# The first of eight groups of a fused attention and feed-forward kernel: where the weights are transferred to, and in what order they are split

**Profile.** One profiled execution on the slowest core, in us unless ns is written; L12 is line 12 of the kernel. 1 busy time (PEld: TensorE's weight loads), 2 busy tenths in 40 slices (PEclk: granted clock), 3 DMA queues, 4 the chain that ended last, 5 costly groups with the idle time before them and its releaser, 6 DMA issues.

```text
span 411.9 us, 6464 instructions
## 1 busy us (share of the span) xinstructions
PE 373.2 (91%) x2212; PEld 327.9 (80%) x2212; DVE 291.7 (71%) x505; ACT 151.6 (37%) x275; POOL 163.9 (40%) x138
## 2 busy tenths in 40 slices
PE   2776758999999999999999999999999999978896
PEld 1566656988898888897898889888989789877685
DVE  1796884589756985699649985697569854985343
ACT  3643514324523352433432452245233434233300
POOL 6536790139411860169014931196107701530000
PEclk9979957999999999999999999999999999989999
DMA  8453210310242014300341024102420035001301
GB/s 271 137 176 106 76 51 28 102 53 1 102 116 66 0 51 130 99 0 25 102 113 40 0 102 118 60 0 73 125 82 0 25 114 144 0 0 36 119 2 51
DMA packets 23934, 29.82 MB, mean 72 GB/s; under 512 B 2544, under 2 KB 12784, under 8 KB 23920
## 3 DMA queue, kind: packets, MB, share of 16 engines
q1 hardware_dynamic: 23360, 28.31, 22.2%
q10 hardware_dynamic: 560, 1.32, 0.9%
HBM read 19.13 MB, written 8.39 MB: 67 GB/s over the span
## 4 chain that ended last, share of the span: by engine, by line
PE 58%; DVE 25%; issue 5%; ACT 3%; DMA 3%; POOL 2%; SPq 2%; ACTq 0%; DVEq 0%; POOLq 0%
PE rows L358 8%; PE rows L360 7%; PE rows L359 7%; PE feat L358 6%; PE feat L360 6%; PE feat L359 6%; DVE soft L1058 4%; DVE ssum L1068 4%; PE aux L358 3%; DVE smx L1063 3%; PE aux L360 3%; PE aux L359 3%; PE feat L410 2%; DMA keep<-in_keep 2%; DVE o_h L1048 2%
## 5 line engine op out<-in xcount | busy, mean ns | idle before, releaser
L863 POOL TENSOR_TENSOR soft<-soft,smx 128x512 f32<-128x512 f32 x32 | 34.1, 1065 | 87.9 <-DVE smx L1063 87.1
L850 POOL TENSOR_TENSOR vdiag<-tmp,keep 128x1024 fp32r<-128x1024 f32 x8 | 16.1, 2008 | 98.5 <-DVE tmp L1032 98.5
L874 POOL TENSOR_TENSOR soft<-soft,srec 128x512 f32<-128x512 f32 x32 | 36.2, 1134 | 2.3 <-DVE srec L1070 2.2
L649 ACT ACTIVATE soft<-soft 128x512 f32<-128x512 f32 x32 | 20.1, 628 | 45.7 <-POOL soft L863 45.7
L358 PE MATMUL feat<-c_y,wd 128*128 128x256 f32 x128 | 36.9, 288 | 0.0
L360 PE MATMUL feat<-c_y,wq 128*128 128x256 f32 x128 | 36.2, 283 | 0.0
L358 PE MATMUL feat<-c_y,wq 128*128 128x256 f32 x128 | 36.1, 282 | 0.0
L359 PE MATMUL feat<-c_y,wd 128*128 128x256 f32 x128 | 36.1, 282 | 0.0
L359 PE MATMUL feat<-c_y,wq 128*128 128x256 f32 x128 | 36.0, 281 | 0.0
L360 PE MATMUL feat<-c_y,wd 128*128 128x256 f32 x128 | 35.9, 280 | 0.0
L613 ACT ACTIVATE probsT<-soft 128x512 fp32r<-128x512 f32 x32 | 20.1, 628 | 32.6 <-DVE soft L1081 32.6
(11 more groups left out here) (203 smaller groups left out, 1143.1 us busy)
## 6 DMA issues: line engine op xcount, KB each, us to landing
xin<-swap SPq DMA_DIRECT2D x16, 256.0 KB, 2.8
xin<-in_x SPq DMA_DIRECT2D x7, 512.0 KB, 3.4
x<-in_x SPq DMA_DIRECT2D x14, 256.0 KB, 2.6
swap<-x SPq DMA_DIRECT2D x14, 256.0 KB, 2.3
out<-x SPq DMA_DIRECT2D x14, 256.0 KB, 2.0
kdiag<-soft SPq DMA_DIRECT2D x64, 32.0 KB, 2.0
staging<-in_wq SPq DMA_DIRECT2D x3, 256.0 KB, 8.0
staging<-in_wo SPq DMA_DIRECT2D x3, 256.0 KB, 2.4
```

The lines of the kernel that those rows point to most:

```text
L649: act.activation(soft[:, p % 3, :], soft[:, p % 3, :], ACT.Exp).then_inc(s_exp, 1)
L850: pool.tensor_tensor(vdiag[:, :, :, 0].rearrange("p s b c d -> p (s b) c d"), vnat.rearrange("p (n e) -> p n e", e=2 * HD)[:, :, HD:2 * HD ...
L863: pool.tensor_tensor(s, s, smx[:, p, :].unsqueeze(2).to_broadcast((P, 2 * HC, SEQ)), ALU.subtract).then_inc(s_sub, 1)
L874: pool.tensor_tensor(s, s, srec[:, p, :].unsqueeze(2).to_broadcast((P, 2 * HC, SEQ)), ALU.mult).then_inc(s_norm, 1)
```

**Old kernel.**

- time, median of 3 runs: 415.81 us (413.96 to 415.96)
- profiled execution, its own time: 413.72 us
- its span: 411.9 us
- mean granted TensorE clock: 0.966 of full speed
- busy: TensorE matmul / VectorE / ScalarE / GpSimd: 91% / 71% / 37% / 40% of the span
- share of the last chain: TensorE / VectorE / issue / ScalarE / DMA: 58% / 25% / 5% / 3% / 3%
- moved by DMA: 29.82 MB

**Computes.**

```python
# a small network makes mixing weights per batch, which mix the 32 tokens
h = gelu(gelu(cond @ W0 + b0) @ W1 + b1)
att = softmax(h @ W2 + b2)                              # 64 x 8
c1 = einsum('boi,bih->boh', einsum('bk,koi->boi', att, weight), x) + (att @ bias_k)[:, :, None]
# attention on c1: 32 heads of 16, one shared key and value head, ALiBi, causal
q = (c1 @ Wq).reshape(64, 32, 32, 16); k, v = split(c1 @ Wkv, 2)
attn = softmax(mask(einsum('bqhd,bkd->bhqk', q, k) * scale + alibi))
x = x + einsum('bhqk,bkd->bqhd', attn, v).reshape(64, 32, 512) @ Wo
# grouped convolution along the 512 axis (9 taps), with a context term
y = conv1d(x, conv_weight, groups=4) + (cond @ c_weight.T)[:, :, None] + fside
# feed-forward: a base matrix and 8 experts of rank 64, weighed by a softmax
coeffs = softmax((y.mean(1) @ Wq2.T) @ keys.T / sqrt(128))
x = x + y @ W_org.T + einsum('be,bser,ero->bso', coeffs, einsum('bsi,eir->bser', y, down), up)
```

**Modification.**

- Each weight gets a fixed place, and its raw fp32 form is transferred straight into the half that the low part will fill: the low part is written over it. There are no staging slots. A weight comes in two transfers of 512 KB in place of four of 256 KB, and none of them waits for a slot.
- The inputs of the small network are the first 338 columns of `start` and come in a transfer of their own; the rest of `start` is a second one. On the ScalarE queue `keep` is transferred before `kvc`.
- ScalarE does both GELUs, then a one-element Exp (its table is loaded there), then the Exp of the network's softmax and the split of `x`, and only then the splits of `kvc` and of `wq`. VectorE splits no weight before the small network's chain is through, and it builds `mixd` of the first group, which GpSimd did.
- TensorE computes the expert matrix behind `queries`, no longer ahead of the network's selection matmul, and the `warm` matmuls are placed anew.
- The low parts of `wq` and `wo` are VectorE's; those of `wd`, `worg` and `wu` are GpSimd's. Eight of the latter (`wd` 3, `worg`, `wu`) move behind the first group's softmax, into GpSimd's program for group 1; the waits of ScalarE and VectorE for `wu` at the end of the first group fall away.

```diff
-START = dict(sel=128, qmask=16, condT=64, w0=128, w1=128, w2=8, b0=1, b1=1, b2=8, bank_bias=128, bank_w=256, kdiag=8,
+START = dict(condT=64, w0=128, w1=128, w2=8, b0=1, b1=1, b2=8, sel=128, qmask=16, bank_bias=128, bank_w=256, kdiag=8,
              cwT=128, fside=1)
...
 WEIGHTS = ["wq", "wo", "wd", "worg", "wu"]
+MLP_N = START_AT["sel"][0]
+SBUF_END = 229344
+W_BYTES = 2 * PH * DIM * 4
...
-        W = {n: sb(n, [P, 2, PH, DIM], F32R) for n in WEIGHTS}
+        W, raw = {}, {}
+        for i, n in enumerate(WEIGHTS):
+            at = SBUF_END - (i + 1) * W_BYTES
+            W[n] = nc.alloc_sbuf_tensor_at(n, [P, 2, PH, DIM], F32R, offset=at)
+            raw[n] = nc.alloc_sbuf_tensor_at(f"{n}_raw", [P, PH, DIM], F32, offset=at + W_BYTES // 2)
...
-        NW = len(WEIGHTS) * PH
-        SLOT = [n % 5 for n in range(NW)]
-        SLOT[17:20] = [5, 6, 2]
-        X1_FREE = 15
-
-        LAST_LO = 17
-
-        def stage(n):
-            u = SLOT[n]
-            return staging[:, u, :] if u < 3 else x1[:, u - 3, :] if u < 5 else tmp[:, u - 5, :]
-
-        def uses(n):
-
-            before = [m for m in range(n) if SLOT[m] == SLOT[n]]
-            return len(before) + 1, (before[-1] if before else None)
...
-            sp.dma_start(start[:, 0:START_N], start_d).then_inc(start_in, 16)
-
-            def load_weight(n):
-                before = uses(n)[1]
-                if before is not None:
-                    sp.wait_ge(w_hi, before + 1)
-                    sp.wait_ge(w_lo, before + 1)
-                name, c = WEIGHTS[n // PH], n % PH
-                sp.dma_start(stage(n), w_d[name][:, c * DIM:(c + 1) * DIM]).then_inc(stage_in[SLOT[n]], 16)
+            sp.dma_start(start[:, 0:MLP_N], start_d[:, 0:MLP_N]).then_inc(mlp_in, 16)
+            sp.dma_start(start[:, MLP_N:START_N], start_d[:, MLP_N:START_N]).then_inc(rest_in, 16)
+
+            def load_weight(name):
+                for k in range(2):
+                    cols = slice(2 * k * DIM, 2 * (k + 1) * DIM)
+                    sp.dma_start(raw[name][:, 2 * k:2 * k + 2, :].rearrange("p a b -> p (a b)"), w_d[name][:, cols])\
+                      .then_inc(w_in[name][k], 16)
...
-            for n in range(7):
-                load_weight(n)
+            load_weight("wq")
+            load_weight("wo")
             sp.wait_ge(x_hi, 1)
             sp.wait_ge(x_lo, NQ)
             load_x(1)
-            for n in range(7, 14):
-                load_weight(n)
+            load_weight("wd")
             sp.wait_ge(zeroed, 3)
             for h in range(HC):
                 spread_k(0, h)
-            for n in range(14, 17):
-                load_weight(n)
-            sp.wait_ge(mix_red, 2)
-            for n in range(17, NW):
-                load_weight(n)
-            sp.wait_ge(w_hi, X1_FREE)
-            sp.wait_ge(w_lo, X1_FREE)
+            load_weight("worg")
+            load_weight("wu")
             for q in range(NQ):
                 load_x1(0, q)
...
-            pe.wait_ge(start_in, 16)
+            pe.wait_ge(mlp_in, 16)
             pe.matmul(small[:, 0:BATCH], st("w0"), st("condT"), start=True, stop=True).then_inc(mlp_mm, 1)
-            pe.matmul(sc[0][:, 0:BATCH], st("cwT"), st("condT"), start=True, stop=True).then_inc(ctx_mm, 1)
             pe.wait_ge(mlp_act, 1)
             pe.matmul(small[:, 0:BATCH], st("w1"), hmlp[:, 0, :], start=True, stop=True).then_inc(mlp_mm, 1)
             pe.wait_ge(mlp_act, 2)
             pe.matmul(small[0:BATCH, 0:MIX], hmlp[:, 1, :], st("w2"), start=True, stop=True).then_inc(mlp_mm, 1)
-
-
-            pe.wait_ge(keep_in, 16)
-            for t in range(PH):
-                mm = pe.matmul(row[0][:, t * EXPERTS:(t + 1) * EXPERTS], kp("wq2")[:, t * P:(t + 1) * P], kp("keysT"),
-                               start=True, stop=True)
-            mm.then_inc(expert_mm, 1)
-            warm(4)
-
-
+            pe.wait_ge(rest_in, 16)
+            pe.matmul(sc[0][:, 0:BATCH], st("cwT"), st("condT"), start=True, stop=True).then_inc(ctx_mm, 1)
             pe.wait_ge(mixs_dve, 7)
             pe.matmul(small[:, 0:NB4 * MIX], st("sel")[0:BATCH, :], diag_att[0:BATCH, :],
                       start=True, stop=True).then_inc(mlp_mm, 1)
-            warm(2)
+            pe.wait_ge(keep_in, 16)
+            warm(6)
+
+            def experts():
...
+                    if isinstance(g, int) and g == 0 and q == 0:
+                        agg()
...
 
-            agg()
             mix(0)
+            warm(2)
             c1_transpose(0)
+            warm(4)
             kv(0)
             queries(0)
+            experts()
 
             pe.wait_ge(zeroed, 3)
             pe.wait_ge(agg_done, 1)
...
             act.dma_start(xin[:].rearrange("p (q c) -> p q c", q=NQ), x_g[:, 0]).then_inc(x_in, 16)
+            act.dma_start(keep[:], keep_d).then_inc(keep_in, 16)
             act.dma_start(tmp[:, 0, :], kvc_d).then_inc(kvc_in, 16)
-            act.dma_start(keep[:], keep_d).then_inc(keep_in, 16)
-
-            def split_weight(n):
-                act.wait_ge(stage_in[SLOT[n]], 16 * uses(n)[0])
-                copy(W[WEIGHTS[n // PH]][:, HI, n % PH, :], stage(n)).then_inc(w_hi, 1)
+
+            def split_weight(name, c):
+                act.wait_ge(w_in[name][c // 2], 16)
+                copy(W[name][:, HI, c, :], raw[name][:, c, :]).then_inc(w_hi[name], 1)
...
             act.wait_ge(mlp_mm, 1)
             act.activation(hmlp[:, 0, :], small[:, 0:BATCH], ACT.Gelu, bias=st("b0")).then_inc(mlp_act, 1)
+            act.wait_ge(mlp_mm, 2)
+            act.activation(hmlp[:, 1, :], small[:, 0:BATCH], ACT.Gelu, bias=st("b1")).then_inc(mlp_act, 1)
+            act.activation(co[:, 3, 0:1], st("b0"), ACT.Exp)
+            act.wait_ge(mixs_dve, 3)
+            act.activation(mixs[0:BATCH, 8:8 + MIX], mixs[0:BATCH, 0:MIX], ACT.Exp).then_inc(mixs_exp, 1)
+            x_split(0)
             act.wait_ge(kvc_in, 16)
             copy(wkv[:, HI], kv_in.unsqueeze(2).to_broadcast((P, PH, 4, 2 * HD)))
             copy(wconv[:, HI].rearrange("p a b -> p (a b)"), tmp[:, 0, 128:512]).then_inc(kvc_hi, 1)
-            act.wait_ge(mlp_mm, 2)
-            act.activation(hmlp[:, 1, :], small[:, 0:BATCH], ACT.Gelu, bias=st("b1")).then_inc(mlp_act, 1)
-            split_weight(0)
-            split_weight(1)
-            x_split(0)
-            split_weight(2)
-            act.wait_ge(mixs_dve, 3)
-            act.activation(mixs[0:BATCH, 8:8 + MIX], mixs[0:BATCH, 0:MIX], ACT.Exp).then_inc(mixs_exp, 1)
-            for n in range(3, 6):
-                split_weight(n)
-            x_split(1)
-            split_weight(6)
+            for c in range(PH):
+                split_weight("wq", c)
             act.wait_ge(agg_done, 1)
             act.wait_ge(kvc_lo, 1)
             c1_bias(0)
             c1_split(0)
-            for n in range(7, 10):
-                split_weight(n)
...
+            split_weight("wo", 0)
+            split_weight("wo", 1)
+            x_split(1)
             kv_split(0)
-            split_weight(10)
+            split_weight("wo", 2)
+            split_weight("wo", 3)
             q_split(0, 0)
-            split_weight(11)
+            split_weight("wd", 0)
+            split_weight("wd", 1)
+            split_weight("wd", 2)
             q_split(0, 1)
-            for n in range(12, 17):
-                split_weight(n)
+            split_weight("wd", 3)
+            split_weight("worg", 0)
             exp(0, 0)
-            split_weight(18)
+            split_weight("worg", 1)
             exp(0, 1)
+            split_weight("worg", 2)
             exp(0, 2)
-            split_weight(17)
+            split_weight("worg", 3)
             probs_split(0, 0)
-            split_weight(19)
+            split_weight("wu", 0)
             probs_split(0, 1)
             exp(0, 3)
+            split_weight("wu", 1)
             probs_split(0, 2)
+            split_weight("wu", 2)
             probs_split(0, 3)
-            act.wait_ge(wu_lo, NW - LAST_LO)
+            split_weight("wu", 3)
...
+            def split_weight(name, c):
+                pool.wait_ge(w_hi[name], c + 1)
+                lo_of(W[name][:, LO, c, :], raw[name][:, c, :], W[name][:, HI, c, :]).then_inc(w_lo[name], 1)
...
+            x_split(0, 0)
+            x_split(0, 1)
             pool.wait_ge(kvc_hi, 1)
             lo_of(wkv[:, LO], kv_in.unsqueeze(2).to_broadcast((P, PH, 4, 2 * HD)), wkv[:, HI])
             lo_of(wconv[:, LO].rearrange("p a b -> p (a b)"), tmp[:, 0, 128:512],
                   wconv[:, HI].rearrange("p a b -> p (a b)")).then_inc(kvc_lo, 1)
-            x_split(0, 0)
-            x_split(0, 1)
-
             pool.wait_ge(keep_in, 16)
-            mix_diag(0)
+            pool.wait_ge(mix_prod, 1)
+            mix_product(1, staging[:, 0, :])
             x_split(1, 0)
             x_split(1, 1)
...
             v_spread(0)
-            pool.wait_ge(kv_lo, 1)
-            mix_product(1, tmp[:, 0, :])
```

(138 more changed lines are left out.)

**Forecast.** Up to about 61 us one chain through all engines bounds the first group, then TensorE the loops. Gains of 7, 1 and 3.38 us, about 11.4, less 1.5 given back, make minus 10 us: 405.8 us, range 402 to 410.

**After the run.** The edit saved 3.0% of the run time.

The changed kernel takes 402.72 us (median of 4 runs, 402.04 to 403.36) against 414.88 us (413.7 to 415.96): 12.2 us less, a ratio of 0.970 with a 95% interval of 0.967 to 0.973. Forecast were 405.8 us, 402 to 410.

What follows compares the result with a forecast made beforehand.

Steps and rivals of the forecast that it cites:

- the two largest terms of the forecast: First group: 7 us gained at the start up to `kv`, and 3.38 us from two low parts of `wu` at the end.
- Up to `kv` and through key spreading and scores: 7 us: Start of the first group: of some 8 us gained at `mix`, 7 us stay up to `kv` and unchanged through scores.
- The 4.5 us for the six warm matmuls: Start, TensorE: after `keep` lands at 8.7 us, six warm matmuls take 4.5 us, so `mix` starts at 13 us.
- ScalarE's wait for a `wu` transfer, 1 us: End of the first group: a wait of 3.83 us ahead of the Exps falls away, of which 1 us counts.
- Two low parts of `wu`, 3.38 us: End of the first group: two low parts of `wu` after the last probabilities fall away, 3.38 us.
- Given back in group 1: 1.5 us: Group 1: eight low parts on GpSimd, 10 us, mostly in idle time; 1.5 us off for spill and slower VectorE instructions.
- The strongest way to the other side: Eight splits delay `v_spread` and group 1's softmax by 10 us, larger transfers delay `keep` by 3: about 418 us; slower 0.04.
- The loops are left alone: Loops behind the first group: TensorE's and unchanged, so the first group's gain should reach the end.

**Why the prediction was right.**

**The main cause.** The first group was bound by one chain through all engines, and that chain got shorter in two places. At the start, the small network no longer waits behind weight splits on ScalarE and VectorE and behind expert and warm matmuls on TensorE; at the end, the attention's result no longer waits behind low parts of `wu`. With the old order of the first front put back alone the network's selection matmul ran at 16.11 us in place of 8.31, and the kernel took 408.95 us, 6.2 us more than the 402.7 us of the changed kernel; with three low parts of `wu` and the waits for them put back alone at the end of the first group it took 405.95 us, 3.2 us more; with both it took 411.39 us. So 8.7 of the 12.2 us are shown by undoing them. TensorE's clock does not explain them: executions with the same mean granted clock of 0.979 took 402.75 and 403.08 us with the changed kernel, 408.24 with the old front, 406.05 with the old end and 411.28 with both. The direction, the place and the two largest terms of the forecast hold. The forecast was 10 us less, 405.8 us in a range of 402 to 410; the measured 402.72 us lies near the lower end of that range. That the terms add up to 10 us, where the spans of the profiles became 10.3 and 10.6 us shorter, is in part luck: two terms were too large, 1.5 us were taken off for group 1 that no run shows, and 1.3 to 2.1 us of the difference lie behind the first store, where the forecast had none.

**"Up to `kv` and through key spreading and scores: 7 us."** The mechanism is right, the size by the profiles too large: `scores` begins at 34.24 and 33.13 us in two profiles of the changed kernel, against 38.66 before, 4.4 and 5.5 us earlier. Two steps failed. The first is the time of `mix`: I had it begin at 13 us, when `keep` and six warm matmuls are through; it begins at 15.6 to 15.9 us. The network was through earlier than I took it to be (the selection matmul runs at 8.3 us), and the warm matmuls did not hold it up; it waited for `mixd`, whose price I had not counted. On VectorE the cast and the subtraction in front of it took 1.28 and 0.95 us beside GpSimd's low part of `kvc`, and 0.20 and 0.23 us with GpSimd held idle. Then `mix` began at 13.53 us and the kernel took 401.26 us. (The 4.5 us for the six warm matmuls were also wrongly worked out: four of them took 3.65 us before, which makes 5.5 us for six. They took 4.67 us and were not what `mix` waited for.) The second is that the gain would pass unchanged to `scores`: from the first matmul of `kv` to that of `scores` there are 11.07 us before and 11.67 and 11.68 after, because `scores` now waits for VectorE's low part of the queries, behind low parts of `wo`, and no longer for the key spreading. That gave 0.6 us back. Charged by its effect on the whole time, undoing the front costs 6.2 us, close to the 7.

**"ScalarE's wait for a `wu` transfer, 1 us."** Too large. The first Exp of the softmax, which stood behind that wait, begins 4.06 us after the first matmul of `scores` before, and 4.23 and 3.84 us after it in two profiles of the changed kernel; the second Exp 5.71 us before, 5.55 and 5.16 after. The whole stretch from `scores` to the second half of `attend` is 19.57 us before, 19.05 and 18.65 after, and 18.24 with both parts put back. So it became 0.5 to 0.9 us shorter, but it has also a new order of GpSimd's and ScalarE's instructions, and no run told what of it is the wait.

**"Two low parts of `wu`, 3.38 us."** Right: from the second half of `attend` to the output projection 7.0 us before, 3.9 and 4.3 after, and 3.2 us in the whole time.

**"Given back in group 1: 1.5 us."** Wrong: nothing was. From the output projection to the first store there are 39.52 us before, 39.43 and 39.41 after. GpSimd works eight low parts from 50.9 to 61.8 us, and then still stands 4.9 us before the values of group 1 are there for it. The strongest way to the other side, that these low parts delay that group by 10 us, did not come about.

**"The loops are left alone."** Nearly: the five loop rounds from the first to the sixth store take 221.51 us before and 221.01 and 221.03 us after, 0.5 us less. What comes behind the sixth store takes 85.6 us before, 84.0 and 84.8 after. This last stretch scatters (84.0 to 85.3 us in seven profiles of the changed kernel and its variants, some with a fall of TensorE's clock there), so its 0.8 to 1.6 us are not a shown effect of the change.

**What is left.** With order and `wu` put back the kernel is still faster than the kernel before, by 3.1 to 4.4 us, depending on which runs of the kernel before are taken (medians 414.44, 414.88 and 415.83 us). Its profile puts 2.9 us of span there: the first store is 2.0 us earlier, the loops 0.5 us shorter, the last stretch (sixth store to end) 0.4 us, which is within its scatter. The rest may be how the runs scatter: the kernel before ran from 413.3 to 417.7 us with a mean granted clock of 0.955 to 0.975, and the changed one from 402.0 to 403.4 us at 0.979 to 0.983. The profiled run of before (413.72 us) was one of its quick ones, so the profiles show 10.4 us and the medians 12.2. Which of the other edits (the fixed places and early transfers themselves, `mixd` on VectorE, transfers in halves, the network's inputs first, the order in the softmax) holds the 2.9 us was not tried.

**Placement by itself.** The title part of the change, weights in their final place without slots, was not measured alone. When most transfers waited for low parts as if for slots, the time rose by 4.5 us to 407.19, against my expectation of 0 to 1 us: in the new order a split of `wd` stands ahead of the second half of the queries on ScalarE, and ScalarE stood 7.42 us for its transfer. The kernel before had no stall at that place. It waited for transfers of `worg` later, 3.27 us up to 39.95 us; the changed kernel still waits there, 4.45 us up to 35.60, off the chain. So the order of the splits that makes the gain needs its transfers early. Whether staging slots with another order would have allowed it was not tried.

**What to carry to other kernels.**

Before the loops fill the machine, look for instructions that stand ahead of a chain's next link in an engine's program without belonging to it: here weight splits ahead of a GELU and of the logits, and low parts of `wu` at the end of a group that are first read 38 us later (at 99.36 us). Moving them cost nothing here, where the receiving engine waited anyway; read its idle time in that stage, not its share of the span. Price a VectorE instruction on such a chain from a row in which GpSimd works beside it, if it will: here small ones of 0.20 and 0.23 us became 1.28 and 0.95.

**What the runs showed of the hardware.**

- Next to a GpSimd instruction of 1.27 us, a VectorE cast of 128x64 took 1.28 us in place of 0.20, and both ended within 0.05 us of each other. The loss was what was left of the neighbour's run, not a factor: the next such cast began at 27.83 us beside a GpSimd instruction that ran from 27.37 to 29.34, took 1.56 us and ended at 29.39.
- The table for Exp took 1.28 us to load, from 5.71 us on, before the logits were ready, and the one-element Exp behind it started at once (7.00 us). Timeline of ScalarE, after:

```profile
5.38 0.31 ACT L734 ACTIVATE hmlp<-aux,soft 128x64 f32<-128x64 f32 x1 [0.78 <-PE aux L357]
5.71 1.28 ACT L735 ACT_TABLE_LOAD   x1
7.00 0.20 ACT L735 ACTIVATE co<-soft 128x1 f32<-128x1 f32 x1
7.11 0.19 ACT L737 ACTIVATE mixs<-mixs 64x8 f32<-64x8 f32 x1
```

The Trainium skill gives the same 1283 ns in "ScalarE: Activation LUTs", section "What ACT_TABLE_LOAD costs", and adds a drain that would make it 2.66 us; this trace has no such gap. The logits were done at 6.85 us and their Exp ran at 7.11, so the table costs the chain 0.2 to 0.3 us.

- Steady matmuls that stream `wo`, `worg` or `wu` (128x512) took 389 to 392 ns in the loops with the weights at their new places, where they took 395 to 397 (the first of three, which can carry a wait, left out for `wo` and `wu`), and those of `worg` began every 227 ns in place of 234. All seven profiles with the new places show it, at a granted clock of 1.00 before as after. Those that load a weight as the stationary operand hardly changed (283 to 289 and 280 to 289 ns). Whether the place is the cause was not tried.
- TensorE's clock fell for some microseconds in the first group of every profile, at places that differ between runs of one kernel: from 10 to 20 us the granted clock was 0.83 in one profile of the changed kernel and 1.00 in the other, matmuls of `mix` took 0.63 us in the one and 0.40 in the other, and `kv` began 1.1 us apart.
